# Layer 0's experts: the down product one step further behind the up product

## The chip, the cores and the metric

The kernel runs on one core of one Trainium2 chip. The metric is the time of one execution on the device in microseconds (us); the median of several executions is compared.

## The reference

Two transformer blocks with adaptive layer norm work on 2048 tokens (8 batches of 256) of 128 features. Each block adds a gated attention and a gated mixture of experts to its input:

```
h = layernorm(x) * (1 + ca) + sa
x = x + ga * attention(h)
h = layernorm(x) * (1 + cb) + sb
x = x + gb * experts(h)
```

The experts of layer 0, which the change concerns, are eight routed experts (128 to 256 to 128 features, the two best by softmax weight are used) and one shared expert:

```
weights     = the two largest of softmax(flat @ router_w + router_b), zero elsewhere
shared_out  = gelu(flat @ sw1 + sb1) @ sw2 + sb2
h1          = gelu(einsum('td,edh->teh', flat, rw1) + rb1)
expert_out  = einsum('teh,ehd->ted', h1, rw2) + rb2
out         = shared_out + einsum('ted,te->td', expert_out, weights)
```

The attention of layer 1 comes next. It takes queries, keys and values from the layer norm of the sum.

## The kernel before

All five engines' programs are written out by hand, with semaphores between them; each engine works its list in order.

The tokens go through layer 0's experts in four pairs of batches, p = 0 to 3, of 512 tokens. A pair has 18 steps, i = 0 to 17: two blocks of 128 hidden features for each of nine experts, the shared expert first (i = 0 and 1). Step u = 18p + i of all 72 runs through the engines so:

- TensorE, up product: three matmuls (L1254 to L1256; high and low halves of weights and input) into PSUM bank u % 4, once the bank's last reader (the gating of step u - 4) is through.
- ScalarE, GELU (L1164) on that bank.
- VectorE, gating (L873): the bank times the expert's weight for each token, into `tmp`. The shared expert's steps have none.
- ScalarE, high part (L1143): the rounded copy, into `hidh[u % 3]`.
- GpSimd, low part (L469): what the rounding left, into `hidl[u % 3]`.
- TensorE, down product (`down0`): three matmuls, again L1254 to L1256, summed over the pair's 18 steps in one bank. Behind that of i = 2, a matmul for the biases (L1483).

ScalarE's order in step u is GELU of u, then the high part of u - 1, then what the step has besides. A high part waits until the buffer is free, three steps back:

```
def high_part(u, source):
    if u >= 3:
        act.wait_ge(s["down_done"], u - 2)
```

TensorE's order in step u is up product u, down product u - 4 (`LAG`), then what the step has besides. All these extra pieces share PSUM bank 7 (`MISC`), each waiting for the reader of the one before; only `project_kv` has bank 4 of its own, and waits there for the reader of its own last use.

The extra pieces of a pair, by step, on the engines concerned:

- the next pair's router: transposes (TensorE i = 2), transform to XT (ScalarE i = 2, L1049) and its high part XH (i = 3), router product (TensorE i = 4), `router_logits` (VectorE i = 4, L616 to L622), the exp with a table load before and behind it (ScalarE i = 6, L1063), `router_weights` in three parts (VectorE i = 7, 9, 10; the last writes W, L659), `weights_back` (TensorE i = 13, reads W);
- the last pair's sum: `gate_experts` (VectorE i = 3, L671), `tokens_back` (TensorE i = 5, transposes into MISC, L1377), `add_experts` (VectorE i = 5, L679), layer norm statistics (VectorE i = 6, 8) and the norm itself (i = 10, 11, L606);
- the last pair's queries, keys and values for the attention: transposes and transform (i = 15), `project_q` (TensorE i = 16, L1384), `project_kv` (TensorE i = 17, and i = 3 of the pair after, L1390), `kv` (VectorE, a tile of 128 tokens each: i = 17, and i = 0, 4, 6 of the pair after, L689 to L700; in pair 1 behind bias rows, L899);
- the statistics and norm of the pair after the next (VectorE i = 1, 4, 15, 16).

SyncE's queue loads a pair's gates (two steps each), stores the finished key/value rows between those loads, and reads them back for the attention. The attention's first scores stand behind the loop, between its last down products.

Of the kernel before, what the change touches and what calls it, by code (L numbers as in the profile page):

```python
# [21 lines left out]
NP = B // 2  # L22
TPP = NT // NP
# [13 lines left out]
GT = HPG * DH * 2  # L37
KVR = 4
LAG = 4
GR = 4  # L40
STEPS0 = (E + 1) * C0
EPS = 1e-5
# [2 lines left out]
def two_block_adaln(nc, a, out, scratch):  # L45
# [4 lines left out]
    with ExitStack() as ctx:  # L50
# [69 lines left out]
        cT = sb("cT", [128, 2, B]); scT = sb("scT", [128, 2, B])  # L120
        G = sb("G", [128, GR, PT])

# [55 lines left out]
        mrow_in = [sem(f"mrow_in{l}") for l in range(2)]  # L178
        gate_in = [sem(f"gate_in{r}") for r in range(GR)]
        block = ctx.enter_context(nc.Block())  # L180
# [31 lines left out]
        def gates_loaded(q):  # L212

            return 16 * sum(gate_loads(m) for m in range(q % GR, q + 1, GR))

# [345 lines left out]
        def _(dve):  # L561
# [142 lines left out]
            def kv(*ts):  # L704

                for t in ts:
                    kv_values(t)
                    kv_parts(t)
# [155 lines left out]
            for u in range(NP * STEPS0):  # L864
                p, i = divmod(u, STEPS0)
                if i >= C0:
                    q = p * E + i // C0 - 1
                    dve.wait_ge(gate_in[q % GR], gates_loaded(q))
                    dve.wait_ge(s["act_ready"], u + 1)
                    if u >= 4:  # L870

                        dve.wait_ge(s["low_ready"], u - 3)
                    v.tensor_tensor(hidf0[:, u % 4, :], P[:, bank_up(u), :], G[:, q % GR, :],  # L873
                                    ALU.mult).then_inc(s["bc_read"], 1)
                if p + 1 < NP:
                    if i == 4:
                        router_logits(0, p + 1)
                    if i in (7, 9, 10):
                        router_weights(0, p + 1, (7, 9, 10).index(i))
                if p + 2 < NP:  # L880
                    if i in (1, 4):
                        ln_stats(1, p + 2, i // 4)
                    if i in (15, 16):
                        ln_apply(1, p + 2, i - 15)
                if p >= 1:

                    if i == 3:
                        gate_experts(0, p - 1)
                    if i == 5:
                        add_experts(0, p - 1)  # L890
                    if i in (6, 8):
                        ln_stats(2, p - 1, i // 2 - 3)
                    if i in (10, 11):
                        ln_apply(2, p - 1, i - 10)
                    if i == 17 and p == 1:

                        dve.wait_ge(s["ld_w1"], 16 * N_LD["ld_w1"])
                        for k in range(2):
                            last = v.tensor_scalar(b1kt[:, k, :], b1k, temp[:, k:k + 1], None, ALU.mult)  # L899
                        link(last)  # L900
                    if i == 17:
                        kv(TPP * (p - 1))
                if p >= 2 and i in (0, 4, 6):
                    kv(TPP * (p - 2) + (1, 2, 3)[i // 3])

            def maxima(g, h):

# [66 lines left out]
            for n in range(NP * C1):  # L974
                p, i = divmod(n, C1)
# [265 lines left out]
        def _(pe):  # L1241
# [243 lines left out]
            for u in range(NP * STEPS0):  # L1485
                p, i = divmod(u, STEPS0)
                if i == 0:
                    pe.wait_ge(s["xl_ready"], p + 1)
                if i < C0:
                    claim(bank_up(u), "act_ready", u + 1)  # L1490
                else:
                    claim(bank_up(u), "bc_read", p * E * C0 + i - C0 + 1)
                split_mm(bank_up(u), block0(i) * D, D, XH[:, p % 2, :], XL[:, p % 2, :], True, True
                         ).then_inc(s["up_ps"], 1)
                if u >= LAG:
                    down0(u - LAG)
                if p + 1 < NP:
                    if i == 2:
                        transpose_tokens(1, p + 1, MISC)
                    if i == 4:  # L1500
                        route(0, p + 1)
                    if i == 13:
                        weights_back(0, p + 1)
                if p >= 1:
                    if i == 5:
                        tokens_back(0, p - 1)
                    if i == 15:
                        transpose_tokens(2, p - 1, MISC)
                    if i == 16:
                        project_q(p - 1)  # L1510
                    if i == 17:
                        project_kv(2 * p - 2)
                if p >= 2 and i == 3:
                    project_kv(2 * p - 3)

            def scores(g, half):
# [20 lines left out]
                    last.then_inc(s["c1_ps"], 1)  # L1537

            scores(0, 0)
            down0(NP * STEPS0 - 4)  # L1540
            scores(0, 1)
            for u in range(NP * STEPS0 - 3, NP * STEPS0):
                down0(u)
# [56 lines left out]
            for n in range(NP * C1):  # L1600
                p, i = divmod(n, C1)
                if n >= 1:
                    gate_up(n)
                if n >= LAG:
                    down1(n - LAG)
                if n == 2:
# [8 lines left out]
                if p >= 1 and i == 7:  # L1615
                    tokens_back(1, p - 1)
            for n in range(NP * C1 - LAG, NP * C1):
                down1(n)
# [96 lines left out]
```

## Time and profile before

| | us |
|---|---|
| median of three runs (lowest, highest) | 466.27 (464.66, 467.26) |
| the profiled execution's own time | 464.93 |
| its span, from the first instruction to the last | 463.1 |
| TensorE busy in the span | 422.3 (91%) |
| VectorE, ScalarE, GpSimd busy | 357.4, 335.9, 253.1 |

A time is that of a whole execution; the span leaves out what lies before the first and behind the last instruction. Busy TensorE is not TensorE at its peak, as its matmuls are pipelined and their records overlap. The mean granted clock of TensorE over the span is 0.856 of full speed. In the names of the profile, PE is TensorE, DVE is VectorE, ACT is ScalarE and POOL is GpSimd; `tmp` is the gating's result, `hidh` and `hidl` are the two parts, `wmod` is the buffer in which the shared expert's GELU leaves its results.

### The profile page before, as it was taken

The page shows a single profiled execution, that of the slowest core. Times are in us where ns is not written, and L with a number is a line of the kernel's source. Part 1 is how long each engine was busy: PE and PEld are TensorE (multiplying, and loading weights), DVE is VectorE, ACT ScalarE, POOL GpSimd, SP SyncE. Part 2 cuts the span into 40 slices and gives each one's busy share as a digit, 9 for nine tenths or more (in the row PEclk, how much of TensorE's full clock was granted, in tenths as well). Part 3 has the DMA queues.
Part 4 walks back from the last instruction along what each step waited for, and adds up shares of the span by engine and source line. Part 5 has one row for each costly group of instructions (what it writes and reads, how often), then busy time and mean ns, then how long its engine had stood idle before and what let it go on. Part 6 is the DMA issues. An engine that isn't in the chain of part 4 may idle for free.

```text
span 463.1 us, 7769 instructions
## 1 busy us (share of the span) xinstructions
PE 422.3 (91%) x2212; PEld 284.5 (61%) x2212; DVE 357.4 (77%) x891; ACT 335.9 (73%) x898; POOL 253.1 (55%) x276
## 2 busy tenths in 40 slices
PE   8999778898899899887898999999899999999995
PEld 6677666686567577554343334444358887887783
DVE  4768795867898879779969897697947777878763
ACT  4356558797688685789889899899946575675552
POOL 3302247796875875841354454434419864656663
PEclk9979999899999999995555555555589999999999
DMA  6730021131133543523047055401415443433640
GB/s 185 216 114 2 0 90 49 45 94 56 37 115 112 142 158 99 158 85 96 26 100 140 18 137 99 116 11 25 115 21 166 123 127 95 134 113 99 188 127 23
DMA packets 45674, 44.68 MB, mean 96 GB/s; under 512 B 5556, under 2 KB 33788, under 8 KB 45632
## 3 DMA queue, kind: packets, MB, share of 16 engines
q1 hardware_dynamic: 45632, 44.19, 34.5%
q8 instruction: 18, 0.29, 0.3%
q14 instruction: 24, 0.20, 0.2%
HBM read 37.73 MB, written 6.44 MB: 95 GB/s over the span
## 4 chain that ended last, share of the span: by engine, by line
PE 43%; DVE 13%; issue 5%; ACT 2%; POOL 1%; POOLq 0%; DVEq 0%; ACTq 0%
PE P L1254 9%; PE P L1256 8%; PE P L1255 8%; PE P L1533 8%; PE P L1523 5%; DVE nm L910 5%; PE P L1390 1%; POOL hidl L469 1%; PE P L1359 1%; DVE O L925 1%; PE P L1278 1%; PE P L1384 1%; DVE P L978 1%; ACT EX L1191 1%; PE P L1377 1%
## 5 line engine op out<-in xcount | busy, mean ns | idle before, releaser
L469 POOL TENSOR_TENSOR hidl<-tmp,hidh 128x512 fp32r<-128x512 f32 x116 | 149.1, 1294 | 75.1 <-ACT hidh L1143 69.4
L1191 ACT ACTIVATE EX<-P,nm 128x256 f32<-128x256 f32 x256 | 116.8, 508 | 8.1 <-DVE nm L910 7.6
L1143 ACT ACTIVATE hidh<-tmp 128x512 fp32r<-128x512 f32 x116 | 73.1, 630 | 44.5 <-DVE tmp L873 20.7
L910 DVE TENSOR_REDUCE nm<-P 128x4 f32<-128x1024 f32 x64 | 77.7, 1218 | 19.0 <-PE P L1523 18.3
L1254 PE MATMUL P<-XH,WH 128*128 128x512 f32 x176 | 76.0, 432 | 1.3 <-DVE O L925 0.5
L1533 PE MATMUL P<-EX,qs 128*32 128x256 f32 x512 | 65.8, 611 | 8.8 <-DVE O L925 8.8
L1256 PE MATMUL P<-XL,WH 128*128 128x512 f32 x176 | 69.8, 397 | 0.0
L1255 PE MATMUL P<-XH,WL 128*128 128x512 f32 x176 | 69.6, 396 | 0.0
L513 POOL TENSOR_TENSOR qs<-qT,rz 128x128 f32<-128x128 f32 x64 | 25.2, 415 | 75.3 <-DVE rz L918 75.3
L873 DVE TENSOR_TENSOR tmp<-P,G 128x512 f32<-128x512 f32 x64 | 43.5, 686 | 24.9 <-ACT P L1164 17.8
L1191 ACT ACTIVATION_READ_ACCUMULATOR EX<-P,nm 128x1 f32 x256 | 62.0, 242 | 0.0
L1254 PE MATMUL P<-hidh,WH 128*128 128x512 f32 x124 | 50.6, 408 | 11.4 <-POOL hidl L469 9.7
L1523 PEld LDWEIGHTS P<-VS,KS 24*128 24x128 f32 x256 | 30.8, 285 | 46.0 <-ACT EX L1191 34.3
L1523 PE MATMUL P<-VS,KS 24*128 24x256 f32 x256 | 48.9, 465 | 2.7 <-ACT EX L1191 1.7
L1223 ACT ACTIVATE wmod<-P 128x512 f32<-128x512 f32 x52 | 30.9, 594 | 25.7 <-PE P L1256 25.7
L1256 PE MATMUL P<-hidl,WH 128*128 128x512 f32 x124 | 49.3, 398 | 0.0
L978 DVE TENSOR_TENSOR P<-wmod,P 128x512 f32<-128x512 f32 x52 | 36.0, 692 | 17.0 <-ACT wmod L1223 15.0
L1255 PE MATMUL P<-hidh,WL 128*128 128x512 f32 x124 | 49.1, 396 | 0.0
L1164 ACT ACTIVATE P<-P,ub 128x512 f32<-128x512 f32 x64 | 41.6, 651 | 4.5 <-PE P L1256 4.2
L986 DVE TENSOR_TENSOR tmp<-P,G 128x512 f32<-128x512 f32 x52 | 35.9, 691 | 8.4 <-POOL hidl L469 2.7
L1254 PEld LDWEIGHTS P<-XH,WH 128*128 128x128 f32 x176 | 33.5, 191 | 11.3 <-issue 3.0
L1255 PEld LDWEIGHTS P<-XH,WL 128*128 128x128 f32 x176 | 33.6, 191 | 8.0 <-issue 1.7
(138 smaller groups left out, 666.7 us busy)
## 6 DMA issues: line engine op xcount, KB each, us to landing
G<-gate_rows SPq DMA_DIRECT2D x56, 256.0 KB, 3.3
kv_parts<-kvs SPq DMA_DIRECT2D x16, 256.0 KB, 2.6
VS<-kv_parts SPq DMA_DIRECT2D x48, 64.0 KB
KS<-kv_parts SPq DMA_DIRECT2D x48, 64.0 KB
G<-gate_rows SPq DMA_DIRECT2D x8, 224.0 KB, 3.1
G<-gate_rows SPq DMA_DIRECT2D x8, 192.0 KB, 3.1
G<-gate_rows SPq DMA_DIRECT2D x8, 160.0 KB, 2.9
X<-in_x SPq DMA_DIRECT2D x4, 256.0 KB, 3.1
```

What stands on the lines that cost most here:

```text
L469: nc.gpsimd.tensor_tensor(hidl[:, u % 3, :], source, hidh[:, u % 3, :].bitcast(fp32), ALU.subtract).then_inc(s["low_ready"], 1)
L873: v.tensor_tensor(hidf0[:, u % 4, :], P[:, bank_up(u), :], G[:, q % GR, :], ALU.mult).then_inc(s["bc_read"], 1)
L910: v.tensor_reduce(nm1[:, g % 4, 2 * h:2 * h + 2, :], P[:, bank:bank + 2, :].rearrange("p j (h s) -> p (j h) s", h=2), AX.X, ALU.max, negat ...
L978: v.tensor_tensor(P[:, bank_u(n), :], act_out[:, n % 3, :], P[:, bank_u(n), :], ALU.mult).then_inc(s["u_read"], 1)
L1143: sc.activation(hidh[:, u % 3, :], source, ACT.Copy).then_inc(s["high_ready"], 1)
L1164: sc.activation(act_out[:, u % 3, :] if i < C0 else P[:, bank_up(u), :], P[:, bank_up(u), :], ACT.Gelu, bias=ub0[:, e, c:c + 1]).then_inc( ...
L1191: last = sc.activation(ex1(g, j)[:, h * S:(h + 1) * S], P[:, bank_s1(g, j), h * S:(h + 1) * S], ACT.Exp, bias=nm1[:, g % 4, j, h:h + 1], a ...
L1254: mm(P[:, bank, :], WH[:, w:w + m], xh, start=start, stop=False)
L1255: mm(P[:, bank, :], WL[:, w:w + m], xh, start=False, stop=False)
L1256: return mm(P[:, bank, :], WH[:, w:w + m], xl, start=False, stop=stop)
L1523: last = mm(P[:, bank_s1(g, j), h * S:(h + 1) * S], KS[32 * j:32 * j + 3 * DH, p % 2, g % GPP, h * D:(h + 1) * D], VS[32 * j:32 * j + 3 * ...
L1533: last = mm(P[32 * j:32 * j + 32, BANK_C1, 0:S], qs4[:, g % 2, j, h, :, :].rearrange("p r d -> p (r d)"), ex1(g, j)[:, h * S:(h + 1) * S], ...
```

## The change

In layer 0's experts the down product of step u - 5 instead of u - 4 follows up product u (`LAG0`); layer 1 keeps `LAG`. The buffers stay as they are. The pieces that need the last pair's full sum move one step later, and so does `router_logits`; two key/value tiles and their `project_kv` move earlier. Behind the loop, one more down product is left, which goes ahead of the second half of the first scores.

```
@@ constants
 LAG = 4
+LAG0 = 5
@@ VectorE, layer 0's steps
                 if p + 1 < NP:
-                    if i == 4:
+                    if i == 5:
                         router_logits(0, p + 1)
...
-                    if i == 3:
+                    if i == 4:
                         gate_experts(0, p - 1)
-                    if i == 5:
+                    if i == 6:
                         add_experts(0, p - 1)
...
-                if p >= 2 and i in (0, 4, 6):
-                    kv(TPP * (p - 2) + (1, 2, 3)[i // 3])
+                if p >= 2 and i in (0, 2, 3):
+                    kv(TPP * (p - 2) + (1, 2, 3)[i // 2 + i % 2])
@@ TensorE, layer 0's steps
-                if u >= LAG:
-                    down0(u - LAG)
+                if u >= LAG0:
+                    down0(u - LAG0)
...
-                    if i == 5:
+                    if i == 6:
                         tokens_back(0, p - 1)
...
-                if p >= 2 and i == 3:
+                if p >= 2 and i == 1:
                     project_kv(2 * p - 3)
@@ TensorE, behind layer 0's steps
             scores(0, 0)
-            down0(NP * STEPS0 - 4)
+            for u in range(NP * STEPS0 - 5, NP * STEPS0 - 3):
+                down0(u)
             scores(0, 1)
```

## Rows read from the trace of the kernel before

**Rows 1.** Windows over the four pairs, their sum: length, then busy time by engine.

```profile
sum 140.50, PE 126.42 PEld 94.21 DVE 111.47 ACT 108.70 POOL 103.30; mean PE 31.61 PEld 23.55 DVE 27.87 ACT 27.18 POOL 25.83
```

**Rows 2.** Groups of the loop, 65 to 206: busy us, mean ns, idle before.

```profile
L469 POOL TENSOR_TENSOR hidl<-tmp,hidh 128x512 fp32r<-128x512 f32 x64 | 81.9, 1293 | 33.0 <-ACT hidh L1143 27.6 <-PE P L1256 4.7
L873 DVE TENSOR_TENSOR tmp<-P,G 128x512 f32<-128x512 f32 x64 | 43.5, 686 | 24.9 <-ACT P L1164 17.8 <-issue 5.5 <-POOL hidl L469 1.3
L1164 ACT ACTIVATE P<-P,ub 128x512 f32<-128x512 f32 x64 | 41.6, 651 | 4.5 <-PE P L1256 4.2
```

**Rows 3.** Timeline, step 38: start us, duration us, engine, line, operation.

```profile
134.28 0.39 PE L1256 MATMUL P<-hidl,WH 128*128 128x512 f32 x1
...
134.78 0.63 ACT L1143 ACTIVATE hidh<-wmod 128x512 fp32r<-128x512 f32 x1
134.98 0.39 PE L1256 MATMUL P<-XL,WH 128*128 128x512 f32 x1
...
135.41 0.66 ACT L1164 ACTIVATE P<-P,ub 128x512 f32<-128x512 f32 x1
```

**Rows 4.** Waits, pairs 1 to 3 (96.1 to 206): us in total, times, longest.

```profile
ACT hidh L1143 <- DVE tmp L873: 16.5, 18, 2.5
...
PE P L1254 <- POOL hidl L469: 5.5, 10, 0.9
...
PE P L1384 <- ACT XT L1049: 1.1, 2, 0.5
...
PE P L1368 <- DVE W L659: 1.0, 2, 0.5
...
PE P L1254 <- ACT hidh L1143: 0.8, 1, 0.8
...
PE P L1390 <- DVE kvs L700: 0.6, 1, 0.6
...
PE P L1377 <- DVE ld L622: 0.4, 1, 0.4
```

**Rows 5.** Timeline of pair 1, steps 33 and 34, ScalarE and TensorE.

```profile
126.90 0.62 ACT L1143 ACTIVATE hidh<-tmp 128x512 fp32r<-128x512 f32 x1
...
127.42 0.99 ACT L1049 ACTIVATE XT<-P,mcol 128x256 f32<-128x256 f32 x2
...
128.56 0.67 PE L1384 MATMUL P<-XT,w1q 128*128 128x512 f32 x1 [0.53 <-ACT XT L1049]
```

**Rows 6.** Timeline of ScalarE, pair 1, steps 24 and 25.

```profile
109.36 1.28 ACT L1063 ACT_TABLE_LOAD   x1
...
112.20 0.66 ACT L1164 ACTIVATE P<-P,ub 128x512 f32<-128x512 f32 x1
```

**Rows 7.** Waits of pair 0 (65 to 96.1).

```profile
PE P L1254 <- POOL hidl L469: 3.8, 2, 1.9
```

**Rows 8.** Timeline of VectorE, pair 1, steps 22 to 28.

```profile
104.35 0.69 DVE L873 TENSOR_TENSOR tmp<-P,G 128x512 f32<-128x512 f32 x1
...
105.39 0.82 DVE L622 TENSOR_TENSOR ld<-lg,nmr 128x32 f32<-128x32 f32 x1
...
106.92 1.17 DVE L597 TENSOR_SCALAR ve<-mv 128x4 f32<-128x4 f32 x1
...
113.42 0.69 DVE L873 TENSOR_TENSOR tmp<-P,G 128x512 f32<-128x512 f32 x1 [2.75 <-ACT P L1164]
...
121.78 0.19 DVE L659 TENSOR_TENSOR W<-oh 128x32 f32<-128x32 f32 x1
```

**Rows 9.** Timeline of VectorE, key/value tiles around the start of pair 2.

```profile
131.75 1.51 DVE L899 TENSOR_SCALAR b1kt<-kvf,temp 128x128 f32<-128x128 f32 x2
...
137.02 1.42 DVE L700 TENSOR_TENSOR kvs<-kvf,kvs 128x256 fp32r<-128x256 f32 x1
...
143.97 0.42 DVE L700 TENSOR_TENSOR kvs<-kvf,kvs 128x256 fp32r<-128x256 f32 x1
```

**Rows 10.** Window 84 to 88: length, busy by engine, granted clock (PEclk, behind POOL).

```profile
84.00:88.00 4.00, 4.00 (x11) 2.76 (x10) 3.97 (x6) 2.38 (x4) 4.00 (x4) 0.57 0.28 97
```

## The prediction

> **What bounds the kernel now.** I read the page first, then the busy time of layer 0's expert loop (65 to 206 us of the span), its waits, and its timeline step by step; nothing outside this loop is changed but its hand-over. A step is u = 18p + i: an up product, GELU, gating (L873), high part (L1143), low part (L469) and a down product.
>
> [rows 1]: over the loop TensorE is busy 126.4 of 140.5 us, the next engine 111.5. A step costs GpSimd 1.29, VectorE 0.69 and ScalarE 0.65 [rows 2] + 0.63 [rows 3], and whatever stands between steps. TensorE's matmuls are listed at 0.39 us, but from the last one of down 33 (134.28) to the last one of up 38 (134.98) are three of them [rows 3]: they follow each other after 0.23, a product takes 0.70 and a step 1.40 us. TensorE is the bound except where it waits. [rows 4] lists those waits for pairs 1 to 3: 9.4 us in 17 waits; a listed wait is short by the 0.16 to 0.17 us by which the record before it overhangs, so they cost 9.4 + 17 x 0.17 = 12.3 us. Eleven of the 17, 6.3 us as listed, stand before a down product whose parts are late. Those are what one more step of distance can remove; the others wait for VectorE's and ScalarE's side work.
>
> **What paces the steps.** hidh and hidl have three buffers and keep them, so high part k still waits for down product k - 3. In [rows 3] down 33 ends at 134.28 + 0.23 = 134.51, and high part 36 starts at 134.78, 0.27 us later; 36 was ready long before, having no gating product. Before, down k - 3 is TensorE's work right behind up k + 1; after, it stands behind up k + 2, and behind whatever TensorE does between the two: transposes, router, sums, projections. ScalarE's order is GELU(u), high part (u - 1), GELU(u + 1): the later high part holds the next GELU. Where high parts are paced by the downs, GELU moves from 0.20 us behind its up product (134.98 + 0.23 = 135.21, GELU 135.41 [rows 3]) to 0.70 (down) + 0.27 + 0.52 (a high part until ScalarE starts the next, 126.90 to 127.42 [rows 5]) = 1.5 us behind it. So most of the extra step is given back on ScalarE.
>
> The Trainium skill ("TensorE: Matmul & The Clock Gate", on the engine queue depths) says that ScalarE's and VectorE's queues are strictly first in, first out, which speaks against this change in just this way. The trace agrees: GELU 25 starts only at 112.20, behind the table loads that began at 109.36 [rows 6], though its up product was done at 109.8.
>
> **The change part by part.** Instructions and DMAs are the same in number; only places move. For each wait I give TensorE's arrival and the event it waits for, in the clock of the trace.
>
> *Pair 0* has no sums and no key/value tiles. The wait of 1.9 us as listed before down 0, one of the two that make 3.8 [rows 7], goes; but the router product behind it then waits for its own input, which comes at the same time. The second, before down 6, shrinks, for with the logits one step later high part 5 comes earlier and the exp 0.5 us sooner; what follows it is set by W. I take -0.4 us, from 0 to -0.5.
>
> *Router product (step 4, pairs 1, 2).* Its transform on ScalarE follows a high part that is released one step later: 0.5 and 0.6 us of new wait, 1.1 in all.
>
> *Sums after the router's (steps 4 to 6).* The transposes back (tokens_back) may write MISC only once router_logits has read it. Before: the logits follow gating 22 (104.35 to 105.04) at once and end by 106.2 (105.39 + 0.82) [rows 8]; TensorE, there at 105.8, waited 0.6. After: GELU 22, and so gating 22, is 0.8 us late (high part 19 waits for down 16); then come the statistics of step 4 (they end at 106.92 + 1.17 = 108.1 and took 1.9), gate_experts (0.9, which lay in idle time in step 3 and is now in the busy one), gating 23 (0.65), and only then the logits (1.25): 105.05 + 0.8 + 1.9 + 0.9 + 0.65 + 1.25 = 110.5, less about 0.2 for overlaps. TensorE is there at 105.8 - 0.4 (pair 0) + 0.5 (router) + 0.7 (up 24, now ahead) = 106.6, so it waits 3.7 us. In pair 2, without those statistics but with the key/value tiles in steps 2 and 3, I get 2.5; in pair 3, waiting for gate_experts alone, 2.1. Sum 8.3. The bound below takes the last statistics operation at nothing instead of 1.17 us: 1.2 less in pair 1.
>
> *What is queued behind that wait.* Up 25 and down 20 (1.4 us), then high part 23, then the two table loads and the exp (109.36 to 112.20, 2.84 us [rows 6]), then GELU 25: 110.35 + 0.5 + 1.4 + 0.27 + 0.6 + 2.84 = 116.0 against 112.20. From gating 25 to W VectorE is serial (113.42 to 121.97, 8.6 us) [rows 8] and has nothing to catch up with, so W comes 3.8 us late, at 125.8; TensorE reaches weights_back, which takes it, at 123.0 and waits 2.9 us. Pair 2 by the same steps gives 2.6: 5.5. Products that wait for gating 25 to 27 in between: 1.4 and 0.9, 2.3.
>
> *Key/value tiles.* project_kv of step 1 overwrites the bank that the tile of step 0 reads. Before it came in step 3 and waited 0.6 as listed [rows 4]. After, two ups and three downs fewer lie before it. From the end of up 35 TensorE does down (0.7), project_kv (0.86), two steps (2.8): it arrives 4.4 us later. VectorE: GELU 35 starts 2.05 us after up 35 (0.7 + 0.27 + 0.52 and the query eviction, 0.55), gating 35 ends at 3.45, the bias rows L899 take 1.2, the two tiles 1.6 and 1.4: 7.65, and 0.1 to TensorE. Wait: 3.4 us in pair 2. Pair 3 has no bias rows and waits 2.4: 5.8 in all. A tile's last operation takes 0.42 us or 1.42, and the bias rows 1.51 [rows 9], long where GpSimd's low parts run beside it. With all of them short the two waits are 2.3 + 1.6 = 3.9, with all long 5.8 + 4.3 = 10.1. I take 5.8, nearer the short, since GpSimd runs dry as TensorE waits.
>
> The Trainium skill ("SBUF — State Buffer", Who interferes with whom) makes this a lock: VectorE with two SBUF inputs is blocked for the whole of a GpSimd operation that reads SBUF. The two durations agree; by that rule tiles that each meet a low part would give the long case, and tiles that meet none the short one: by it alone the sum lies between +15.2 and +21.4 us.
>
> *project_q (step 16).* Its input is transformed on ScalarE behind the high part of step 15: 127.42 to 128.41, and TensorE starts at 128.56 [rows 5]. After, that high part waits for the down which runs right before project_q: 0.27 + 0.52 + 1.0 + 0.15 = 1.9 us, three times, 5.7.
>
> *Key/value stores* on SP keep their place in the queue, ahead of the last gate loads of a pair. The tiles that they wait for come at steps 0, 2 and 3 instead of 0, 4 and 6, so the gate loads behind them start no later in their pair: 0, and hidden by the four to six steps until those gates are used.
>
> *Hand-over.* The product moved behind the first scores is work that was done in the loop, so it costs nothing by itself. Gating 71, the key/value tile and the first maxima behind it, which set the start of the attention, come 1.85 later by the same ScalarE pacing against 0.7 of product not yet done: +1.1.
>
> **Sum.** New waits 1.1 + 8.3 + 5.5 + 2.3 + 5.8 + 5.7 = 28.7; removed 12.3 (I let all of them go); 28.7 - 12.3 - 0.4 + 1.1 = +17.1 us. The profiled execution took 464.93 us (span 463.1), so 482.0. Its time lies 1.3 below the median of the three runs, 466.27, which would give 483.4; I stay at 482. Everything after the loop is a chain, so it shifts whole.
>
> **Rivals.**
>
> - *Half of it* (0.22). The router's lateness is partly absorbed: with gating 22 on time and short statistics, tokens_back and W wait half (6.9 instead of 13.8) and the rest stands: +10 us, 475; with no lateness at all +3, 468. For it: VectorE was idle before gating 22. Against: gate_experts now falls in the busy step.
> - *Faster* (0.10). One mechanism: the high parts wait for gating and not for the downs, so the later release costs nothing, and the extra step takes most of the 12.3 us. For it: the waits view puts 16.5 us of ScalarE's idle time before high parts down to gating [rows 4]. It decides from the point at which a high part starts later by its gating than by its down in the steps that feed the router and the projections; in [rows 3] it does not. It gives back half to all of the 12.3: 453 to 459.
> - *Same* (0.07). Each wait taken from a down is met again at the next up product, which needs gating u - 4, or at W: 464 to 468. For it: from gating 25 to W VectorE alone sets the pace, and no distance between products changes that.
> - *Slower still through TensorE's clock* (0.13). After the wait of 1.9 us at down 6 the clock was granted at 0.57 from 84 to 88 [rows 10], 1.2 GHz for most of it: 4 us at 0.57 are 1.7 us lost. Four waits of 2.5 us and more could bring that each: +7, 489. A wait of the same length at down 0 brought none. The Trainium skill ("TensorE: Matmul & The Clock Gate", Part 1) has an idle array fall back to the half rate, and by it each of these waits may bring this; no row of the loop shows a wait of over 2 us.
>
> **How the numbers follow.** The forecast itself has 0.48, with a range of its own of 479 to 486 from the bounds of the key/value tiles (-1.9, +4.3) and the statistics (-1.2). For 8 in 10 I add the half case and the lower part of the clock case, and leave out faster, same and the far end: 469 to 490. A difference of 0.5% (2.3 us) is about what a measurement of this kernel can tell from no change. Faster 0.10, same 0.07, slower 0.48 + 0.22 + 0.13 = 0.83.
>
> **What would show it.** In the profile after: TensorE waits at tokens_back of pair 1 for router_logits for 3 us or more; at project_kv of step 1 in pair 2 for the key/value tile, again 3; waits before down products nearly gone; high parts 0.27 us behind the downs of one step later and GELU over a microsecond behind its up product; the table loads of pair 1 some 3.5 us later against the loop's start; the loop some 157 us instead of the 140.5 of [rows 1]. It is wrong if gating, not the down, releases the high parts in steps 0 to 5, or if VectorE reaches the logits by TensorE's arrival.

## The result, and the profile after

The kernel after the change takes 497.42 us (median of 10 runs, 494.23 to 506.05), the kernel before 466.18 on the same chip: a ratio of 1.0652, 95% interval 1.0614 to 1.069. Ratios leave out executions more than 1.5% above the fastest of their kernel, so they need not equal the quotient of the two medians. It is 31.2 us slower; forecast were 17. The profiled execution took 496.58 us, its span is 494.8. The lines of the code stand one further down than before (L1143 is L1144, L1254 is L1255, L1390 is L1391).

I cut both spans at the same instructions (first up product of a pair, end of up product 71, second group of scores), and set beside each difference what the steps of the prediction come to in that stage (17.3 together, by rounding; 0.7 us of pair 0's gain is the down product that moves behind its end, and stands in the later stages):

| stage | before | after | difference | predicted |
|---|---|---|---|---|
| up to the first up product | 65.23 | 65.79 | +0.6 | 0 |
| pair 0 | 30.89 | 29.78 | -1.1 | -1.1 |
| pair 1 | 35.44 | 42.34 | +6.9 | +5.4 |
| pair 2 | 35.92 | 47.53 | +11.6 | +7.6 |
| pair 3, to the end of up product 71 | 31.14 | 40.44 | +9.3 | +3.6 |
| to the second group's scores | 7.11 | 10.27 | +3.2 | +1.8 |
| rest of the attention | 132.97 | 134.23 | +1.3 | 0 |
| layer 1 | 124.41 | 124.38 | 0 | 0 |

The windows of the kernel after, over the four pairs of the loop (length, busy time of PE, PEld, DVE, ACT and POOL, then the granted clock):

```profile
65.80:95.60 29.80, 25.48 (x112) 19.09 (x113) 21.69 (x60) 24.32 (x40) 22.91 (x21) 1.00 0.22 72
95.60:137.90 42.30, 33.28 (x141) 24.27 (x140) 26.49 (x73) 27.16 (x47) 27.01 (x22) 0.96 0.21 69
137.90:185.40 47.50, 36.80 (x145) 27.04 (x144) 27.35 (x74) 27.13 (x47) 25.18 (x20) 0.89 0.32 84
185.40:233.30 47.90, 38.48 (x153) 28.05 (x151) 30.52 (x54) 26.55 (x45) 27.85 (x22) 0.93 0.35 99
sum 167.50, PE 134.05 PEld 98.45 DVE 106.05 ACT 105.16 POOL 102.95; mean PE 33.51 PEld 24.61 DVE 26.51 ACT 26.29 POOL 25.74
```

Against [rows 1] VectorE, ScalarE and GpSimd did no more work than before. TensorE is busy for 7.6 us more, though it has the same products; and 33.5 us of the loop it is idle, where it was 14.1. The waits of pairs 1 to 3 (us in total, times, longest), to be laid beside [rows 4]:

```profile
ACT hidh L1144 <- PE P L1257: 41.9, 31, 7.1
...
PE P L1391 <- DVE kvs L701: 7.3, 2, 3.7
...
PE P L1378 <- DVE ld L623: 5.7, 2, 3.5
...
PE P L1385 <- ACT XT L1050: 5.3, 3, 1.8
...
PE P L1369 <- DVE W L660: 5.1, 2, 2.6
...
PE P L1378 <- DVE yT L672: 2.7, 1, 2.7
...
PE P L1255 <- DVE tmp L874: 1.3, 2, 0.8
...
PE P L1255 <- POOL hidl L470: 0.8, 3, 0.4
```

The last row is what the change was to remove: 5.5 us in ten waits of a down product for its low part became 0.8 in three. The first row is what it cost: ScalarE's high parts now stand 41.9 us waiting for the matmuls of down products; before, the waits of high parts were for gating [rows 4], but for one of 1.6 us. The rows between are TensorE waiting for VectorE's and ScalarE's side work. From the groups of instructions of the loop after (busy, mean ns, then idle before and what ended it) one sees how far the hold reaches; the gating's 24.9 us of idle time were in [rows 2]:

```profile
L874 DVE TENSOR_TENSOR tmp<-P,G 128x512 f32<-128x512 f32 x64 | 43.8, 687 | 57.2 <-ACT P L1165 46.3 <-issue 7.8 <-POOL hidl L470 2.8
L1165 ACT ACTIVATE P<-P,ub 128x512 f32<-128x512 f32 x64 | 41.4, 646 | 0.0
L1144 ACT ACTIVATE hidh<-tmp 128x512 fp32r<-128x512 f32 x64 | 40.3, 630 | 42.9 <-PE P L1257 26.6 <-DVE tmp L874 16.2
```

A routed expert's GELU never waits for its product any more (0.0): it stands behind a high part that waits. Over steps 6 to 71 it starts 2.31 us behind its up product in the median, where it was 0.83.

One place shows all that went on, the start of pair 2 in the timeline of the kernel after:

```profile
138.60 0.65 ACT L1165 ACTIVATE P<-P,ub 128x512 f32<-128x512 f32 x1
...
141.92 1.48 DVE L701 TENSOR_TENSOR kvs<-kvf,kvs 128x256 fp32r<-128x256 f32 x1
...
144.21 0.43 DVE L701 TENSOR_TENSOR kvs<-kvf,kvs 128x256 fp32r<-128x256 f32 x1
144.69 2.08 PE L1391 MATMUL P<-w1vk,XT 128*128 128x256 f32 x4 [3.65 <-DVE kvs L701]
...
146.99 0.63 PE L1256 MATMUL P<-XH,WL 128*128 128x512 f32 x1
147.42 0.63 PE L1257 MATMUL P<-XL,WH 128*128 128x512 f32 x1
...
148.70 0.63 PE L1257 MATMUL P<-hidl,WH 128*128 128x512 f32 x1
...
149.43 0.63 ACT L1144 ACTIVATE hidh<-wmod 128x512 fp32r<-128x512 f32 x1 [7.08 <-PE P L1257]
149.96 0.64 ACT L1165 ACTIVATE P<-P,ub 128x512 f32<-128x512 f32 x1
```

GELU 35 starts at 138.60, 2.06 behind its up product (136.54). The two tiles behind its gating are done at 144.64, and TensorE has waited 3.65 us for it. The high part of step 36 had its input long before, and waits 7.08 us for down product 33, which stands behind that wait on TensorE; GELU 38 stands behind the high part, 2.1 us behind its product. And the matmuls behind the wait follow each other after 0.43 us (146.99, 147.42) instead of the 0.23 of [rows 3].

That last fact has a view of its own. The granted clock of four stretches of the loop after, as windows:

```profile
126.00:129.50 3.50, 3.20 (x10) 2.47 (x11) 3.12 (x9) 1.18 (x2) 1.29 (x1) 0.52 0.00 0
143.20:150.00 6.80, 5.31 (x15) 4.28 (x16) 1.37 (x5) 0.57 (x2) 0.00 (x0) 0.50 0.26 77
160.20:163.60 3.40, 3.40 (x9) 2.28 (x7) 1.39 (x5) 0.99 (x2) 0.64 (x2) 0.51 0.67 189
191.00:197.80 6.80, 5.58 (x13) 4.45 (x14) 1.10 (x4) 0.85 (x2) 0.14 (x1) 0.50 0.25 77
```

In these 20.5 us TensorE ran at the lower of its two levels, 1.2 GHz. They begin within or right behind the waits at weights_back (pair 1), project_kv and tokens_back (pair 2) and project_kv (pair 3). Of TensorE's 17.5 busy us in them a share of 1 - 0.23/0.43 was lost, 8.1 us. Before, the loop had one such stretch, in pair 0 [rows 10].

### The profile page after: what moved, and what is told of

The parts are those of the page before. It is cut to its first block, busy times and chain, and to the rows that moved or that the text cites. A ratio compares the mean times of both kernels' runs of the same rounds, so it can differ in the third digit from the quotient of the medians.

```text
span 494.8 us, 7766 instructions
## 1 busy us (share of the span) xinstructions
PE 432.2 (87%) x2212; PEld 289.1 (58%) x2212; DVE 355.2 (72%) x891; ACT 334.2 (68%) x898; POOL 252.9 (51%) x276
## 4 chain that ended last, share of the span: by engine, by line
PE 36%; DVE 10%; issue 4%; DMA 2%; ACT 1%; POOL 1%; POOLq 0%; SPq 0%; DVEq 0%; ACTq 0%
PE P L1534 7%; PE P L1255 7%; PE P L1257 7%; PE P L1256 7%; PE P L1524 5%; DVE nm L911 4%; DMA attention_rows<-O 2%; PE P L1360 1%; DVE O L926 1%; PE P L1279 1%; PE P L1391 1%; DVE P L979 1%; PE P L1385 1%; DVE kvs L700 1%; DVE tmp L987 1%
## 5 line engine op out<-in xcount | busy, mean ns | idle before, releaser
L1144 ACT ACTIVATE hidh<-tmp 128x512 fp32r<-128x512 f32 x116 | 73.1, 630 | 64.4 <-PE P L1257 29.5
L1255 PE MATMUL P<-XH,WH 128*128 128x512 f32 x176 | 77.6, 441 | 2.7 <-DVE tmp L874 1.3
L1534 PE MATMUL P<-EX,qs 128*32 128x256 f32 x512 | 66.8, 619 | 7.4 <-DVE O L926 7.3
L1257 PE MATMUL P<-XL,WH 128*128 128x512 f32 x176 | 70.6, 401 | 0.0
L1192 ACT ACTIVATION_READ_ACCUMULATOR EX<-P,nm 128x1 f32 x256 | 60.5, 236 | 0.0
L1524 PEld LDWEIGHTS P<-VS,KS 24*128 24x128 f32 x256 | 31.8, 298 | 48.5 <-ACT EX L1192 36.3
L1524 PE MATMUL P<-VS,KS 24*128 24x256 f32 x256 | 50.2, 481 | 4.0 <-DVE kvs L701 2.8
L1255 PE MATMUL P<-hidh,WH 128*128 128x512 f32 x124 | 50.6, 408 | 2.9 <-POOL hidl L470 2.1
L1257 PE MATMUL P<-hidl,WH 128*128 128x512 f32 x124 | 49.8, 402 | 0.0
L1255 PEld LDWEIGHTS P<-XH,WH 128*128 128x128 f32 x176 | 34.4, 195 | 15.2 <-DVE tmp L874 3.6
```

The costliest lines, as they stand in the source:

```text
L1144: sc.activation(hidh[:, u % 3, :], source, ACT.Copy).then_inc(s["high_ready"], 1)
L1192: last = sc.activation(ex1(g, j)[:, h * S:(h + 1) * S], P[:, bank_s1(g, j), h * S:(h + 1) * S], ACT.Exp, bias=nm1[:, g % 4, j, h:h + 1], a ...
L1255: mm(P[:, bank, :], WH[:, w:w + m], xh, start=start, stop=False)
L1257: return mm(P[:, bank, :], WH[:, w:w + m], xl, start=False, stop=stop)
L1524: last = mm(P[:, bank_s1(g, j), h * S:(h + 1) * S], KS[32 * j:32 * j + 3 * DH, p % 2, g % GPP, h * D:(h + 1) * D], VS[32 * j:32 * j + 3 * ...
L1534: last = mm(P[32 * j:32 * j + 32, BANK_C1, 0:S], qs4[:, g % 2, j, h, :, :].rearrange("p r d -> p (r d)"), ex1(g, j)[:, h * S:(h + 1) * S], ...
```

## The experiments

Each kernel differs from the one after by the edit shown, unless it says otherwise, and was timed beside the kernel before on the same chip. "Half rate" is how long the loop ran at the lower clock in the profiled execution: 3.4 us before, 20.5 after.

**Which part carries it.** Three kernels take the change apart: places_alone has the new places with four steps, lag_alone the five steps with all places as before, kv_places_back puts only the key/value tiles back.

```diff
places_alone
-LAG0 = 5
+LAG0 = 4
...
lag_alone
-                    if i == 5:
+                    if i == 4:
                         router_logits(0, p + 1)
...
-                    if i == 4:
+                    if i == 3:
                         gate_experts(0, p - 1)
-                    if i == 6:
+                    if i == 5:
                         add_experts(0, p - 1)
...
-                    if i == 6:
+                    if i == 5:
                         tokens_back(0, p - 1)
...
lag_alone and kv_places_back
-                if p >= 2 and i in (0, 2, 3):
-                    kv(TPP * (p - 2) + (1, 2, 3)[i // 2 + i % 2])
+                if p >= 2 and i in (0, 4, 6):
+                    kv(TPP * (p - 2) + (1, 2, 3)[i // 3])
...
-                if p >= 2 and i == 1:
+                if p >= 2 and i == 3:
                     project_kv(2 * p - 3)
```

Expected of places_alone: 

> Edit: the changed kernel with the down product back at four steps behind (and the tail of before), all new places kept. Theory 1: GELU is on time again (0.2 us behind its up product); project_kv at step 1 still waits some 1.5 to 2.5 us twice, tokens_back behind the later logits 1 to 2 us twice: 470 to 476 us. Theory 2: most of the loss stays, 488 to 497. Theory 3: between them, 476 to 484, as long as the waits of over 2 us stay.

Expected of lag_alone: 

> Edit: the kernel before with the down product five steps behind and its tail to match, all sums, router and key/value places as before. Theory 1: the hold on ScalarE remains (project_q waits 1.9 us three times, the router product 0.5 twice, GELU 1.5 us behind its up product), and what it delays on VectorE at steps 4 to 10 comes on top: 474 to 482 us. Theory 2 (the places cost, not the distance): 460 to 466, no slower than before. Theory 3 (most of the loss is TensorE's clock, which falls in the waits that the places make): 466 to 470.

Expected of kv_places_back: 

> Edit: the changed kernel with the key/value tiles and their projection back in the places of before (tiles at steps 0, 4, 6, project_kv at step 3). Theory 1 (a high part is released one step later with three buffers and holds the next GELU on ScalarE; the new places add waits of their own; the clock falls in the longest): the two waits of 3.8 us at project_kv and the half-rate stretches at them (143.2 to 150.0 and 191.0 to 197.8) go, some 10 to 13 us, and 1 to 2 come back as VectorE is busier at steps 4 and 6: 485 to 489 us against 497. Theory 2 (the new places alone cost, five steps are harmless): the same or a little more, 483 to 487. If those waits only hid another that ends as late: 493 to 497.

Measured: places_alone 470.43 us, ratio 1.0092 (1.0063 to 1.012); lag_alone 481.98, 1.0341 (1.0292 to 1.039); kv_places_back 490.26, 1.0533 (1.0468 to 1.0598). So the five steps cost 15.5 us alone, and the places 3.9 alone; but on top of the five steps the sums' and the router's places cost 8.3 and the key/value tiles' 7.2 more, 15.4 together: the places are dearer where ScalarE is held. Kv_places_back lies in none of the ranges that I had given it; the other two lie in the first of theirs. The middle one of these steps can be read on TensorE: from lag_alone to kv_places_back the waits at tokens_back grow from 2.3 to 7.5 us, start to start, and half rate from 6.8 to 13.7 us.

**The hold on ScalarE.** Two kernels take it away in different ways and keep all five steps and new places: four_buffers gives hidh and hidl a fourth buffer in layer 0, laid where a tensor of the attention comes to lie later; high_part_later leaves three buffers, but puts the high part two steps behind its GELU instead of one, so that the next GELU doesn't stand behind it.

```diff
four_buffers
-                if u >= 3:
-                    act.wait_ge(s["down_done"], u - 2)
-                sc.activation(hidh[:, u % 3, :], source, ACT.Copy)
+                if u >= hb(u):
+                    act.wait_ge(s["down_done"], u - hb(u) + 1)
+                sc.activation(high_of(u), source, ACT.Copy)
...
high_part_later
-                if u >= 1:
-                    high0(u - 1)
+                if u >= 2:
+                    high0(u - 2)
...
+            high0(NP * STEPS0 - 2)
             high0(NP * STEPS0 - 1)
```

Expected of four_buffers: 

> Edit: the changed kernel with four buffers for the high and the low part in layer 0 instead of three (the fourth lies in memory that the attention uses later), so that high part u waits for down product u - 4. Five steps and all new places kept. Theory 1: high parts come free one step earlier, as before the change, GELU is again 0.2 us behind its up product, project_q waits 0.7 instead of 1.95 us, the waits at tokens_back and W shrink to 1 us or less; only project_kv at step 1 still waits 1.5 to 2.5 us: 466 to 476 us. Theory 2 (the places): 490 to 497, nearly no change. Theory 3 (the clock): as the waits that stay, 480 to 490.

Expected of high_part_later: 

> Edit: the changed kernel, three buffers, all new places; on ScalarE step u takes GELU u and then high part u - 2 instead of u - 1. Then the down product that a high part waits for lies in TensorE's step u again and not in u + 1. Theory 1 in its form 'the order on ScalarE holds the next GELU': GELU is 0.2 us behind its up product, and the time is near that of four buffers, 468 to 476 us. In its other form, 'the buffer itself comes free too late, whatever stands behind it': the chain from a down to the high part, the low part and the next down is as long as in the changed kernel, 488 to 498.

Measured: four_buffers 471.24 us, 1.0094 (1.0058 to 1.013); high_part_later 471.7, 1.0152 (1.0099 to 1.0206). By the medians either gives back 26 of the 31 us, by the ratios 26 and 23. The waits of the loop of four_buffers, 65 to 225 us (its lines stand further down, L1144 at L1159 and L1257 at L1272):

```profile
ACT hidh L1159 <- DVE tmp L889: 14.3, 13, 2.7
ACT P L1180 <- PE P L1272: 13.2, 6, 5.3
...
ACT hidh L1159 <- PE P L1272: 0.6, 1, 0.6
```

High parts no longer wait for down products (0.6 us; in the change it is 40.6 over the same stretch), and GELU waits for its own product again. High_part_later tells more, for there the buffers come as late as ever. Its timeline of pair 2, ScalarE's work and the last matmuls of down 39 and up 45 (L1258 is the L1257 of the change):

```profile
146.08 0.65 ACT L1165 ACTIVATE P<-P,ub 128x512 f32<-128x512 f32 x1
146.16 0.40 PE L1258 MATMUL P<-hidl,WH 128*128 128x512 f32 x1
...
146.66 0.63 ACT L1144 ACTIVATE hidh<-tmp 128x512 fp32r<-128x512 f32 x1
146.86 0.39 PE L1258 MATMUL P<-XL,WH 128*128 128x512 f32 x1
147.29 0.66 ACT L1165 ACTIVATE P<-P,ub 128x512 f32<-128x512 f32 x1
```

Down 39 ends at 146.16 + 0.23 = 146.39, and high part 42 starts 0.27 later, at its release, just as in the change; in 43 of 66 steps it is within half a microsecond (41 in the change). But now that down product stands ahead of the next up product (146.86 + 0.23 = 147.09), and the next GELU starts 0.20 behind it; over steps 6 to 71 it is 0.20 in the median. So it isn't the late buffer by itself that costs, but what stands behind the high part in ScalarE's order.

What these two kernels give back includes clock: in their profiled executions the loop ran at half rate for 10.2 us (four_buffers) and not at all (high_part_later, its fastest execution of four). What stays, some 5 us, is at the new places: in high_part_later TensorE still waits 5.2 us as listed at project_kv of step 1 in pairs 2 and 3, and 2.7 at tokens_back of pair 3. The same two edits with the old places, below, are 4.8 and 7.9 us faster.

**TensorE's clock.** In filled_waits matmuls of ones, whose result nobody reads, go ahead of the pieces that wait: 28 before project_kv of step 1, 26, 16 and 18 before tokens_back in pairs 1 to 3, 8, 18 and 18 before weights_back in pairs 0 to 2. The pieces behind them then wait 0.6 to 0.8 us, with one exception: the group before tokens_back of pair 3 writes bank 4, which the key/value tile reads there, so it waited itself until 197.66, and tokens_back came at 200.67, 1.6 us after its input was ready (199.11).

```diff
                     if i == 6:
+                        fill(4, (0, 26, 16, 18)[p])
                         tokens_back(0, p - 1)
...
                     if i == 13:
+                        fill(4, (8, 18, 18)[p])
                         weights_back(0, p + 1)
...
                 if p >= 2 and i == 1:
+                    fill(MISC, 28)
                     project_kv(2 * p - 3)
```

```profile
63.80:95.20 31.40, 27.94 (x120) 20.96 (x121) 20.67 (x60) 24.32 (x40) 22.97 (x21) 0.95 0.24 69
95.20:136.20 41.00, 36.72 (x186) 27.42 (x184) 26.54 (x73) 27.14 (x47) 27.03 (x22) 1.00 0.25 71
136.20:180.20 44.00, 39.79 (x207) 29.90 (x206) 28.20 (x74) 27.10 (x47) 25.20 (x20) 1.00 0.33 94
180.20:228.90 48.70, 42.49 (x199) 31.63 (x197) 31.41 (x54) 26.58 (x45) 27.80 (x22) 0.96 0.35 94
```

Pairs 1 and 2 run at full clock (0.96 and 0.89 after) and are 1.3 and 3.4 us shorter, 4.8 together; the three stretches that went there held 11.9 busy us of TensorE, 5.5 at the same share. In pair 3 the stretch of 6.8 us went too, but one of 3.4 came 0.9 us behind the wait of the late group, and up to up product 71 the pair is 0.9 longer (41.30 against 40.44). Pair 0 has a stretch that the kernel after did not have, and is 1.6 longer, while the time ahead of the loop is 2.0 shorter; both the stretch (from 72.3) and that time lie ahead of the first added matmul of the loop (87.7). So the 5.2 us between the medians are not the price of the clock. That the clock costs several us in pairs 1 and 2 is shown; pair 3's share, 5.58 x 0.47 = 2.6, is worked out by the same factor only.

**Five steps without the hold.** If the hold was all, five steps with every place as before should lose nothing once it is gone, and might show the gain. From lag_alone: lag_alone_four_buffers, lag_alone_high_later (run twice) and lag_alone_both_edits add the edits above; four_steps_high_later is the control, the kernel before with the high part later.

```diff
four_steps_high_later, in the kernel before
-                if u >= 1:
-                    high0(u - 1)
+                if u >= 2:
+                    high0(u - 2)
...
+            high0(NP * STEPS0 - 2)
             high0(NP * STEPS0 - 1)
```

Expected of lag_alone_four_buffers: 

> Edit: five steps behind, all places as before, four buffers for the high and the low part in layer 0. Theory 1: without the hold on ScalarE the fifth step is what it was meant to be; the 6.3 us of listed waits before down products shrink by half or more, W stays VectorE's: 461 to 465 us, below the 466.5 of before. If VectorE's chain to W sets the pace of every pair, the waits move behind it: 465 to 468. If five steps cost something else, 470 or more.

Expected of lag_alone_high_later: 

> Edit: five steps behind, all places as before, three buffers, on ScalarE high part u - 2 behind GELU u instead of u - 1. Theory 1: near the one with four buffers, 461 to 466 us, perhaps a little more as the exp of the router then stands behind one high part less and the last two high parts come later at the hand-over. If the buffer and not the order is what holds: 476 to 483, as five steps alone.

Expected of its second run: 

> Five steps, all places as before, the high part two steps behind its GELU, run once more, for its first interval reached from 0.9916 to 1.0005. If it is faster, the ratio is again 0.993 to 0.998 and the two runs together leave 1 out; if not, it is 0.998 to 1.002.

Expected of lag_alone_both_edits: 

> Five steps with all places as before, four buffers and the high part two steps behind its GELU. Theory (either edit by itself already takes ScalarE's hold away, so the second has nothing left to take): between the two that have one of the edits each, 462 to 467. Rival (what is left with one edit is still the release of the buffers): the second edit brings 2 us and more beyond the better one, below 461.5.

Expected of four_steps_high_later: 

> The kernel before (four steps, all places as before) with one edit on ScalarE: the high part of step u - 2 instead of u - 1 behind GELU u. It is the control for the order alone. Theory (a high part that ScalarE works one step later takes a step from the distance to its down product, and the fifth step of the products gives just that back): with four steps the low part comes about 1.4 us later and the down product meets it, so waits before down products grow from 17 to well over 20 in the loop, and the median is above the kernel before: 468 to 478, ratio 1.005 to 1.025. Rival (the order on ScalarE is the whole gain, and the distance does nothing): 461 to 465, as the five steps with the same order.

| steps, edit | us | ratio to before (95%) |
|---|---|---|
| five, none (lag_alone) | 481.98 | 1.0341 (1.0292 to 1.039) |
| five, four buffers | 466.42 | 1.0011 (0.9979 to 1.0043) |
| five, high part later | 463.78 | 0.996 (0.9916 to 1.0005) |
| the same again | 463.57 | 0.9945 (0.9923 to 0.9967) |
| five, both | 465.49 | 1.0008 (0.9977 to 1.0039) |
| four, high part later | 468.84 | 1.0099 (1.0068 to 1.0129) |

Either edit takes the whole 15.5 us away; both together bring nothing further. But only with the high part later and three buffers is anything gained; four buffers come out like the kernel before, in the second of their ranges and not in the first. In the profiled executions the loop ran at half rate for 10.2 us with four buffers and with both edits, and for 3.4 us with the high part later, both times; whether that is the difference no run here separates. The control speaks against the order alone as the gain: with four steps it loses 1%. Waits of down products for the low part, 65 to 225, in four_steps_high_later and then in lag_alone_high_later (before: 9.3 us in 12):

```profile
PE P L1256 <- POOL hidl L470: 13.2, 14, 2.0
```

```profile
PE P L1256 <- POOL hidl L470: 3.3, 7, 0.7
```

Their number did not grow to over 20, as I had expected, but their time did. A high part that ScalarE works a step later takes a step from the distance to the down product, and the fifth step gives it back. Each edit alone loses, the two together gain about half a per cent; the interval of the first run still touches 1, that of the second does not.

**The places under the hold and without it.** In logits_back and sums_back one of the two places that cost 8.3 us together goes back; sums_moved_high_later has five steps, the high part later, the logits and the key/value tiles at their old places and only the sums one step later.

```diff
logits_back
-                    if i == 5:
+                    if i == 4:
                         router_logits(0, p + 1)
...
sums_back
-                    if i == 4:
+                    if i == 3:
                         gate_experts(0, p - 1)
-                    if i == 6:
+                    if i == 5:
                         add_experts(0, p - 1)
...
-                    if i == 6:
+                    if i == 5:
                         tokens_back(0, p - 1)
```

Expected of logits_back: 

> The change, with the router's logits alone at step 4 of VectorE's list as before, under the hold. Theory (the transposes back come late because the gates of the sum and the logits now stand in the same busy steps, whichever goes first, and W is late by ScalarE's hold): only one gating, 0.65 us, is taken out of the wait in pairs 1 and 2, and a little of W: 492 to 497. Rival (the logits' new place is what the 8.3 us between key_value_places_back and lag_alone cost): 487 to 490.

Expected of sums_back: 

> The change, with the sums' pieces (gates, transposes back, addition) at steps 3 and 5 as before and the logits at step 5, under the hold. Theory (the gates and the logits in one busy step are the cause; either one put back parts them): the gates wait for the last down product of the pair before, VectorE stands still there, but the logits follow at once; 489 to 494, and the waits at the transposes back fall from 8.9 us to 6 to 7.5. Rival (the place of the sums alone is the 8.3 us): 487 to 490 with the wait near 2.3, as in the five steps alone.

Expected of sums_moved_high_later: 

> Five steps, the high part two steps behind its GELU, the logits and the key/value tiles at their places of before, and only the sums (gates, transposes back, addition) one step later, as the change has them. In the five steps alone the transposes back wait for the gates, as the last down product of a pair now ends a step later. Theory (without the hold, places cost what VectorE's order makes of them, 1 us a pair at most, and the later sums spare TensorE a wait of some tenths): 462 to 467. Rival (the places of the sums are what costs in the change, hold or no hold): 468 and more.

Measured: logits_back 494.5 us, 1.0579 (1.0518 to 1.064); sums_back 497.0, 1.0669 (1.061 to 1.0728); sums_moved_high_later 462.13, 0.9928 (0.9907 to 0.9948). For sums_back both expectations missed: it is no faster than the change. The waits of tokens_back in logits_back, and then in sums_back:

```profile
PE P L1378 <- DVE yT L672: 6.0, 3, 2.6
```

```profile
PE P L1378 <- DVE ld L623: 6.1, 2, 3.4
...
PE P L1378 <- DVE yT L672: 2.5, 1, 2.5
```

With the logits back TensorE waits for the gates of the sum (yT) in all three pairs; with the sums back it waits for the logits (ld) in pairs 1 and 2. Either piece is late by itself, so only both at their old places bring the wait down to 2.3 us (lag_alone; in its pair 1, which has no key/value tiles, from 3.65 to 1.14). Half rate was 23.9 us in logits_back and 27.3 in sums_back, in one profiled execution of each: which stretches fall to the lower clock moves by several us with small changes, and differences of 2 or 3 us between these kernels can't be given to one wait.

Without the hold the sums one step later are no loss: sums_moved_high_later has the lowest median of all, 3.8 us below the kernel before, though its interval overlaps those of lag_alone_high_later. From it to high_part_later, 9.6 us more, only the logits and the key/value tiles move, so those two places cost without the hold as well. Its waits of TensorE in the loop at the up and down products:

```profile
PE P L1256 <- DVE tmp L874: 2.8, 3, 1.2
PE P L1256 <- POOL hidl L470: 1.7, 4, 0.7
```

## Why the prediction was right, and where it was wrong

**Direction and mechanism** held. ScalarE's high part is paced by the down product of three steps before, which comes a step later, and GELU stands behind it. Four_buffers and high_part_later each undo one link of that, the buffer and the order, and each gives back 26 us by the medians. The waits before down products all but went. GELU moved by 1.5 us in the median (0.83 to 2.31 behind its product), where the paced case of the prediction has 1.3 (0.20 to 1.5).

**The terms on TensorE** can be compared one by one, in pairs 1 to 3, as start to start less the usual distance:

| new wait | predicted | measured |
|---|---|---|
| router product | 1.1 | 0.56 + 0.55 = 1.1 |
| tokens_back | 3.7 + 2.5 + 2.1 = 8.3 | 3.65 + 2.43 + 2.86 = 8.9 |
| weights_back | 2.9 + 2.6 = 5.5 | 2.70 + 2.72 = 5.4 |
| products behind late gatings | 2.3 | 0.67 + 0.27 + 0.92 = 1.9 |
| project_kv of step 1 | 3.4 + 2.4 = 5.8 | 3.81 + 3.82 = 7.6 |
| project_q | 5.7 | 3 x 1.95 = 5.9 |
| sum | 28.7 | 30.8 |

Less the 12.3 us removed, of which 0.4 stayed (before down 25), that is 18.9 us of waits where 16.4 were forecast. Five of the six terms are within 0.7 us. That of the late gatings is so by luck: 1.4 and 0.9 were forecast for pairs 1 and 2; measured are 0.9 in pair 1, none in pair 2, and 0.9 in pair 3, where none was forecast. Pair 0 met its -1.1 in part by luck too: its waits grew by about 1 us (with a new one of 1.5 at weights_back), and the half-rate stretch of [rows 10], which the forecast did not count, did not come, some 1.6 us by the matmuls' spacing.

**The step that failed is the sum: it has no term for TensorE's clock.** The three pairs grew by 27.8 us, 8.9 more than their waits. I had the clock as a rival, "Slower still through TensorE's clock", with 0.13 and "+7", because the loop before showed it once, behind one wait of 1.9 us and not behind another [rows 7, 10]. Seven new waits of 2.4 to 3.8 us brought four stretches, 20.5 us at half rate, 8.1 us by the matmuls' spacing. The size in the rival was about right; what was wrong was to leave it out of the likeliest case, when the same text put seven waits into the loop, each longer than the one that had done it. Filled_waits shows 4.8 us of it in pairs 1 and 2. The Trainium skill ("TensorE: Matmul & The Clock Gate", Part 1) has an idle array fall back to the half rate; the windows from 143.2 and 191.0 agree, as both begin within a wait of 3.8 us. Yet not every long wait did it: behind tokens_back of pair 1 (3.65 us) the clock stayed full. In kv_places_back, whose pair 1 has the same order and the same two waits (3.65 and 2.70), it was the other way about: a stretch began at 110.1, 1.2 us behind the wait at tokens_back, and none at weights_back.

**Mis-sized: the key/value tiles in pair 3 and at the hand-over.** I took the two waits at project_kv nearer to short operations, 5.8 between 3.9 and 10.1; they were 7.6. In pair 3 both long operations of the first tile ran beside a pair of low parts. The timeline after:

```profile
187.99 2.65 POOL L470 TENSOR_TENSOR hidl<-tmp,hidh 128x512 fp32r<-128x512 f32 x2 [0.96 <-ACT hidh L1144]
188.05 1.36 DVE L700 CAST kvs<-kvf 128x256 fp32r<-128x256 f32 x1
...
189.44 1.48 DVE L701 TENSOR_TENSOR kvs<-kvf,kvs 128x256 fp32r<-128x256 f32 x1
...
191.41 0.29 DVE L700 CAST kvs<-kvf 128x256 fp32r<-128x256 f32 x1
191.74 0.43 DVE L701 TENSOR_TENSOR kvs<-kvf,kvs 128x256 fp32r<-128x256 f32 x1
192.22 2.07 PE L1391 MATMUL P<-w1vk,XT 128*128 128x256 f32 x4 [3.65 <-DVE kvs L701]
```

The second tile met GpSimd idle, and its two operations took 0.29 and 0.43 instead of 1.36 and 1.48. GpSimd does run dry as TensorE waits, as I argued, but only for the second tile. The lock of the Trainium skill ("SBUF — State Buffer", Who interferes with whom), which the prediction cited for an operation with two SBUF inputs, agrees with both tiles' last operation, which has two (1.48 and 0.43). The operation before it, a CAST with one input, was lengthened alike (1.36 against 0.29). At the hand-over a tile met two low parts again (229.74 to 232.31): its two operations took 1.31 and 1.38 us, before 0.75 and 0.43, and the stage grew by 3.2 instead of 1.8. The 1.3 us of the attention were not looked into; the 0.6 ahead of the loop lies within what that stretch varies by, 63.7 to 67.2 us over all profiled executions, though no edit touches it.

**The bounds** were too narrow on top for the same reason: 490 took in the lower part of the clock case only. Of the other rivals, "Half of it" fell, as tokens_back and weights_back waited in full; "Same" fell with it, as these waits came on top of what was taken away. "Faster" fell for this kernel, but its condition was the right one: with the high part later five steps take most of the waits before down products away, and are worth 2.3 to 2.5 us with the old places and 3.8 with the sums moved, not the 6 to 12 I gave it. With four buffers, where high parts do not hold ScalarE either, they were worth nothing that could be measured.

## What to carry to other kernels

Before one stage of a pipeline is moved further back, ask who recycles the buffers that it releases, and what stands behind that wait in its engine's order: here a fourth buffer, or the waiting instruction one place later in ScalarE's list, was worth 26 us of the 31 that the change cost. Where a forecast puts new waits before TensorE as long as one behind which the trace already shows the lower clock (here 1.9 us), price the matmuls behind a part of them at that clock too, in the sum and not as a side case: here four of seven had such a stretch.

## What the runs showed of the hardware

- With matmuls that nobody needs put into TensorE's waits, pairs 1 and 2 went from a granted clock of 0.96 and 0.89 to 1.00 and became 4.8 us shorter.
- At half rate a 128x512 matmul follows the one before after 0.43 us instead of 0.23, so a stretch of 6.8 us costs some 2.5 of work; the record of one shows 0.63 instead of 0.39.
- The time at half rate in the loop doesn't follow the sum of the waits: sums_back had about the same waits as the change, but 27.3 us at half rate against 20.5, in one profiled execution of each. The loop of high_part_later had waits of 2.6 to 2.9 us at project_kv, tokens_back and weights_back and ran at full clock throughout.
- The key/value tile's CAST and TENSOR_TENSOR (128x256) took 0.29 and 0.43 us while GpSimd was idle and up to 1.36 and 1.48 beside its low parts.
